# Centring and relu of the first normalisation on GpSimd, the row's scale at the eviction of the product with Wa

## The diff under test

For the first normalisation GpSimd computes the negated mean and the variance plus epsilon, then `h1 = max(x - mean, 0)` itself, and then the power that gives the row's scale `rs1`. ScalarE no longer writes `h1`. The scale is positive and belongs to the row, so it commutes with the relu and with the product: ScalarE applies it as it evicts the product with Wa, in one instruction for each graph of the pair. The shift `nm1` is no longer computed here. The power waits until the eviction of the pair before has read `rs1`. The second normalisation keeps its form.

```diff
@@ VectorE, prep_vectors
                     if t == 1:
-                        wait(dve, S["nm1_d"], c)
+                        wait(dve, S["rs1_d"], c)
+                        wait(dve, S["ng1_d"], c)
                         moments(c, xin[q.pp], bn1, mv1, S["bn1_d"], S["mv1_d"], 1)
@@ ScalarE, step
-                        a(rf[q.pp][:, :, :], psA, ACT.Copy).then_inc(S["rf_d"], 1)
+                        act.wait_ge(S["rs1_d"], c + 1)
+                        for k in range(2):
+                            last = a(rf[q.pp][:, k, :], psA[:, k, :], ACT.Copy, scale=rs1[:, k:k + 1])
+                        last.then_inc(S["rf_d"], 1)
...
-                    if t == 9 and even and prep:
-                        act.wait_ge(S["nm1_d"], c + 1)
-                        wait(act, S["h1Tp"], c)
-                        normalized(h1, xin[q.pp], rs1, nm1, S["h1_d"])
@@ GpSimd
+            def centred(f):
+
+                c = f.pair
+                pool.wait_ge(S["mv1_d"], 2 * c + 2)
+                wait(pool, S["h1_d"], 2 * c)
+                g.tensor_scalar(tt1[:, 1], mv1[:, :, 0], -1.0, None, ALU.mult).then_inc(S["ng1_d"], 1)
+                g.tensor_scalar(tt1[:, 0], mv1[:, :, 1], EPS, None, ALU.add).then_inc(S["ve1_d"], 1)
+                pool.wait_ge(S["ng1_d"], c + 1)
+                wait(pool, S["h1Tp"], c)
+                for k in range(2):
+                    g.tensor_scalar(h1[:, k, :], xin[f.pp][:, k, :], tt1[:, 1, k:k + 1], 0.0, ALU.add, ALU.max)\
+                     .then_inc(S["h1_d"], 1)
+                pool.wait_ge(S["ve1_d"], c + 1)
+                wait(pool, S["rf_d"], c)
+                g.tensor_tensor(rs1[:, :], tt1[:, 0], mhalf[:, :], ALU.pow).then_inc(S["rs1_d"], 1)
@@ GpSimd, even_step
                 if f.within(NB):
-                    deviations(f.pair, mv1, tt1, rs1, nm1, ("mv1_d", "ve1_d", "ng1_d", "rs1_d", "nm1_d"), S["h1_d"])
+                    centred(f)
```

More of the change, by code:

```diff
@@ L194, in build @@
             x_in0 x_in1 a_in0 a_in1 xp_in0 xp_in1 e_out eb_in0 eb_in1 o_out0 o_out1
-            bn1_d mv1_d rs1_d nm1_d h1_d h1Tp h1T_d rfp rf_d rfhi rfS_d rfb_d adjQ_d
+            bn1_d mv1_d rs1_d h1_d h1Tp h1T_d rfp rf_d rfhi rfS_d rfb_d adjQ_d
             adjTp adjT_d ahi adjS_d maskN_d rank_d rank_c deg_d offs_d oo_d key_d
```

## The program it belongs to

```python
h = jnp.maximum(_layernorm(x, axis=-1), 0.0)        # (x - m) / sqrt(v + eps), then relu
x = x + _L0_gnn_ref(h, adj, adj, ...)
# inside:
rf = jnp.einsum('bjd,fd->bjf', r, Wa)               # r is h
Wf = jnp.einsum('bijf,gf->bijg', ssp(g @ W1 + b1), W2) + b2
y = jnp.einsum('bjf,bijf->bif', rf, Wf * A * A)
# later: x = x + swish-graph-network(maximum(_layernorm(x), 0), adj)
```

## The kernel as it stood

| what | before |
|---|---|
| median of 3 runs | 826.38 us (826.01 to 828.27) |
| the profiled execution | 825.95 us |
| its span in the profile | 824.1 us |
| PE busy | 779.2 us, 95% |
| PEld busy | 671.0 us, 81% |
| DVE busy | 695.1 us, 84% |
| ACT busy | 673.2 us, 82% |
| POOL busy | 292.3 us, 35% |
| chain that ended last, share on PE | 90% |

### One profiled run, no edit

How to read it: one execution, slowest core, us unless ns; L and a number is a source line. 1 busy time by engine, 2 the same in 40 slices (tenths; PEclk the granted TensorE clock), 3 DMA queues, 4 the chain that set the end, 5 groups by cost and what they waited for, 6 DMA issues and landing times.

```text
span 824.1 us, 20894 instructions
## 1 busy us (share of the span) xinstructions
PE 779.2 (95%) x5638; PEld 671.0 (81%) x5638; DVE 695.1 (84%) x2929; ACT 673.2 (82%) x1377; POOL 292.3 (35%) x579
## 2 busy tenths in 40 slices
PE   3789999999999999999999999999999999999972
PEld 2578888888888888888888888888888888888762
DVE  3788888998888899888889988888998888888662
ACT  2677888888888888888888888888888888888853
POOL 3533344423334442333444233344423334431110
PEclk9999999999999999999999999999999999999995
DMA  3111111121111101111210111121021111101100
GB/s 105 48 50 39 52 60 50 34 59 60 46 50 60 56 28 59 60 43 55 59 53 31 60 60 39 57 59 55 28 60 59 49 48 53 47 25 46 53 7 13
DMA packets 46881, 40.67 MB, mean 49 GB/s; under 512 B 4784, under 2 KB 38192, under 8 KB 46768
## 3 DMA queue, kind: packets, MB, share of 16 engines
q1 hardware_dynamic: 46768, 39.35, 16.0%
HBM read 34.81 MB, written 4.52 MB: 48 GB/s over the span
## 4 chain that ended last, share of the span: by engine, by line
PE 90%; DVE 4%; ACT 2%; issue 2%; DMA 1%; POOL 0%; SPq 0%; DVEq 0%; ACTq 0%; POOLq 0%
PE psT L319 44%; PE psY L319 19%; PE psM L319 14%; PE psX L319 11%; PE psM L412 1%; PE psM L401 1%; PE psX L388 1%; DVE Q L545 1%; DVE Wsc L519 1%; DVE msg L527 1%; DMA cst<-in_packed 1%; ACT KG L768 0%; DMA eb<-edge_values 0%; ACT ex L715 0%; ACT zexp L741 0%
## 5 line engine op out<-in xcount | busy, mean ns | idle before, releaser
L319 PE MATMUL psT<-parts,Q 128*128 128x384 f32 (+1 forms) x1280 | 268.4, 332 | 10.2 <-DVE Wsc L519 5.4
L519 DVE SCALAR_TENSOR_TENSOR Wsc<-KG,cst,psT 128x128 f32<-128x128 f32 x640 | 195.1, 341 | 49.7 <-ACT KG L768 49.4
L319 PEld LDWEIGHTS psT<-wT,hid 128*128 128x128 f32 x1280 | 168.6, 190 | 56.9 <-issue 56.1
L319 PEld LDWEIGHTS psT<-parts,Q 128*128 128x128 f32 x1280 | 192.5, 191 | 24.3 <-issue 15.2
L319 PE MATMUL psT<-wT,hid 128*128 128x128 f32 x1280 | 208.0, 285 | 1.0 <-DVE msg L527 0.4
L319 PE MATMUL psY<-Wsc,msg 128*128 128x128 f32 x1280 | 196.7, 276 | 0.0
L768 ACT ACTIVATE KG<-psT 128x512 f32<-128x512 f32 x320 | 188.9, 591 | 8.2 <-PE psT L319 7.6
L527 DVE SCALAR_TENSOR_TENSOR msg<-psT,eT,KG 128x128 f32<-128x128 f32 x640 | 193.4, 343 | 1.5 <-PE psT L319 1.3
L319 PEld LDWEIGHTS psY<-Wsc,msg 128*128 128x128 f32 x1280 | 170.9, 192 | 1.6
L864 POOL TENSOR_SCALAR tt<-mv 128x2 f32<-128x2 f32 x64 | 17.6, 275 | 379.0 <-DVE mv L509 376.7
L545 DVE SCALAR_TENSOR_TENSOR Q<-iota,oo,Qend 128x640 fp32r<-128x640 f16 x128 | 124.0, 969 | 0.0
(11 more groups left out here) (89 smaller groups left out, 1134.7 us busy)
## 6 DMA issues: line engine op xcount, KB each, us to landing
eb<-edge_values SPq DMA_DIRECT2D x128, 160.0 KB, 3.1
xin<-in_x SPq DMA_DIRECT2D x32, 128.0 KB, 3.0
adjin<-in_adj SPq DMA_DIRECT2D x32, 128.0 KB, 3.0
xpost<-in_x SPq DMA_DIRECT2D x32, 128.0 KB, 2.9
out<-res SPq DMA_DIRECT2D x32, 128.0 KB, 2.8
edge_values<-erow SPq DMA_DIRECT2D x64, 5.0 KB
cst<-in_packed SPq DMA_DIRECT2D x1, 582.5 KB, 4.4
iota<-in_slots SPq DMA_DIRECT2D x1, 320.0 KB, 5.0
```

The lines of the kernel that those rows point to most:

```text
L319: return nc.tensor.matmul(o, a, b, start=start, stop=stop)
L519: v.scalar_tensor_tensor(Wsc[b.p4][:, t * P:(t + 1) * P], KG[b.p4][:, t, 0, :], tcol[:, t:t + 1], psT[:, bank(b, t), 1, :], ALU.is_equal, ...
```

## Forecast, written ahead of the run

TensorE's products were taken to bound the kernel; a start gain of 0.5 to 0.9 us once, after the second half eviction's 0.3, and nothing per step gave 826.4 - 0.7 = 825.7 us, range 823.0 to 828.0.

## Measured

Run time went down by 1.1%.

The kernel after takes 817.12 us (median of 4 runs, 816.54 to 817.18) against 826.19 us for the kernel before beside it (825.04 to 828.27). The ratio is 0.9888, with a 95% interval of 0.9873 to 0.9903: faster by 1.1%, about 9 us.

A forecast was written before the change was run, and what follows sets the result against it.

The forecast's parts named there:

- The step that failed: Pipeline between 100 and 700 us: TensorE waits 0.2 us in all, so products set each step; nothing gained per step.
- GpSimd's work for the first normalisation: GpSimd in the full pipeline: its results feed products a step later, so it lies off the path.
- The rival on the fast side: TensorE ahead of its expansions: freer ScalarE removes most of 5.4 us waiting for VectorE's masked products, to 821 us; faster, chance 0.24.
- the range of 12 to 25 us: ScalarE over 32 pairs: gains 12 us if half evictions cost like relu halves, up to some 25 if less.
- The rival on the slow side: ScalarE's longer eviction delays second hidden half and chunk copy 0.6 us per pair; TensorE 0.12, 4 us, to 830; slower, chance 0.11.
- The gain at the start: First normalisation at the start: relu ends near 10.2 instead of 11.1, eviction returns 0.3; 0.5 to 0.9 us once.
- 1.1 was estimated from the mask: GpSimd's two additions with a maximum: 1.1 us for both, estimated from the mask's 1.10 us for 256 columns.

## Review

### Why the prediction missed

**The outcome and its cause.** The kernel went from 826.19 to 817.12 us. The cause is a collision between GpSimd and VectorE that the change removed without naming it. In the kernel before, once per pair of graphs, GpSimd's subtraction in the split of adjT, the transposed adjacency (two operands of 128x256), started 0.10 us ahead of VectorE's instruction for the first half of Q, the matrix that expands the edge list (two inputs of 128x640 in SBUF), and that took 1.31 us instead of 0.88. VectorE runs without a gap from there to messages that a later expansion of TensorE waits for, so a pair took 24.0 us instead of 23.6. In the kernel after, GpSimd's relu stands ahead of the split and pushes the subtraction behind Q. The proof is the kernel before with one added wait that starts the split after that half of Q: ScalarE kept its relu and its one eviction, and the kernel took 815.89 us.

**The size follows the overlap.** With the subtraction 0.10 us ahead of Q (kernel before) Q took 1.31 us; 0.31 us ahead (the relu moved behind the split, and likewise the scale at the eviction alone with the relu on ScalarE) 1.11 us; after it 0.88 us. A pair took 24.0, 23.83 and 23.56 to 23.60 us, the kernel 826, 820 to 822, and 815 to 817 us. The stretch of Q reaches the pair nearly one for one. Among kernels with one eviction of the product with Wa, Q is 0.43 us longer and a pair 0.44 us; among those with two, Q is 0.23 us longer and a pair 0.23. So the 0.40 us per pair of the change is 0.44 from the collision less 0.04 for the second eviction. In the first three kernels Q ended 0.68 us after the subtraction did: 421.94 - 421.26 before, 420.34 - 419.66 and 418.26 - 417.58 in the other two.

In the Trainium skill, "SBUF — State Buffer", sections "SBUF: two separate sides" and "Who interferes with whom", a VectorE instruction with two SBUF inputs contends with a GpSimd instruction that reads SBUF, and the one that starts first keeps the shared ports for its whole length. The traces agree on who loses: Q grew to 1.31 us behind the subtraction; where Q came first, in the kernel after, it stayed at 0.88 us and GpSimd's cast, started inside it, grew from 0.40 to 0.61 us; with the relu moved behind the split, the relu started inside Q and grew from 1.44 to 2.01 us. They differ for a tiny operand: GpSimd's power on 128x2 began 0.15 us ahead of Q and ran for 0.72 us, and Q still took 0.88.

**The step that failed.** The prediction said that TensorE's waits between 100 and 700 us come to 0.2 us in all, so a step is as long as its products and nothing per step can be gained. That is the missed step. A step was longer than its products by what the collision cost, 0.44 us per pair. The row counts gaps between modelled ends of matmuls; in the same stretch the weight loads of the expansions idled 12.0 us. With only the split delayed that fell to 4.6 us, while the kernel became 10.7 us faster. In the kernel after it is 1.0 us, but there 5.8 us more idle time stands ahead of the small products behind the two evictions. So this idle time is a sign that something can be gained, and not its size; nor is PE's busy time, which fell by 10.6 us in the kernel after and as far, to 768.4 us, with the relu behind the split and half of the gain. The prediction also read GpSimd's work for the first normalisation only for its own results, and put it off the path. True for the results, wrong for the place: what stood behind it on GpSimd moved, and that ran against VectorE's critical instruction. Before the run, the trace had both signs: two halves of Q at 1.31 and 0.87 us in the same pair, and the subtraction 0.10 us ahead of the long one.

**The rival on the fast side** was that a freer ScalarE gives TensorE up to 5.4 us. It named a gain near the right size with the wrong cause. ScalarE lost 14.8 us of busy time, inside the range of 12 to 25 us that was worked out, and it bought nothing measurable: with all of ScalarE's work left in place and only the split delayed, the kernel was as fast (815.89 us), although the 5.4 us of waiting for VectorE's masked products grew to 6.5, and with ScalarE as free as in the kernel after but the split early again it took 822.11 us. Of two kernels that both evict once and have no collision, one with the relu on ScalarE and one without it, each took 23.56 us for a pair.

**The rival on the slow side** was the second eviction instruction. It makes the eviction 0.62 us long instead of 0.38, so it adds 0.24 us where 0.6 was allowed for, and costs TensorE 0.04 us per pair where that rival had 0.12: with one eviction and no scale a pair took 23.56 us instead of 23.60, the kernel 814.99 us. The direction held, at a third of its price per pair, about 1 us in all by the pairs and 2.1 us by the medians, where 4 were allowed for.

**The gain at the start**, forecast at 0.5 to 0.9 us behind the second eviction, came out smaller. The relu ended at 10.13 us, where 10.2 was forecast, and 0.6 us of the transpose's 0.97 us is left once the shorter transfer is taken off. But the product behind the eviction started only 0.64 us earlier (13.59 against 14.23 us), 0.28 without the transfer. Where the relu stayed on ScalarE and waited only for the negated mean, the transpose came 1.70 us earlier than before, 1.49 without that kernel's shorter transfer: what helps at the start is the shorter chain ahead of the relu, and not GpSimd. And the 0.28 us did not last: the first transpose of edge values came at 28.9 us against 29.0, and the filling then lost about 0.7 us. The start also differs from trace to trace: the transfer of the constants took 4.01 to 5.27 us in the six traces. TensorE's granted clock from 30 to 40 us, kernel before (us, busy time of each engine, PEclk, DMA share, GB/s):

```profile
30.00:40.00 10.00, 6.83 (x40) 4.85 (x39) 7.38 (x35) 6.32 (x14) 2.69 (x6) 1.00 0.24 69
```

The same stretch of the kernel after:

```profile
30.00:40.00 10.00, 8.55 (x39) 6.80 (x38) 7.64 (x36) 6.41 (x13) 2.62 (x6) 0.74 0.18 62
```

The granted clock was 1.00, which is 2.4 GHz, before, and 0.74 on average after: there it was 0.50, which is 1.2 GHz, from 29 to 35 us. TensorE was busy for 8.55 us with 39 matmuls against 6.83 us with 40. Ahead of the fall, from 26 to 28 us, it was busy for 0.82 us in the kernel after and for 1.28 us in the kernel before. The kernel with one eviction, which also has the relu on GpSimd ahead of the split, shows 0.72 there; the kernels with the split delayed, with the relu behind the split and with the relu back on ScalarE show 1.00. What makes the clock fall there was not tested. GpSimd's two relu instructions took 1.44 us for a pair where 1.1 was estimated from the mask, which hurt nothing.

### What to carry to other kernels

When work lands on GpSimd or leaves it, list what stands behind it in that queue and which VectorE instruction each of those will now meet: that order can be worth more than the work moved. Look for it by comparing the durations of one and the same instruction at its different places in the loop; a group with 0.88 us at one place and 1.31 us at the other names the collision. And a TensorE that is busy for 597.6 of 600 us, as in the kernel before from 100 to 700 us, with next to no waits, is not proof that its products set the pace: check the idle time of its weight loads and whether another engine runs without a gap up to each expansion.

### What the runs showed of the hardware

- A VectorE scalar_tensor_tensor with two SBUF inputs (128x640, float16) is held by a GpSimd subtraction of 128x256 that started before it and ends 0.68 us after that one does, though alone it takes 0.88 us; as an estimate from these two, the hold ends 0.2 us before the subtraction's record does. The order of starts decides who is stretched: Q from 0.88 to 1.31 us behind the subtraction, GpSimd's cast from 0.40 to 0.61 us behind Q.
- A GpSimd instruction on 128x2 elements in SBUF that started first (the power, 0.72 us) did not stretch it.
- GpSimd's addition with a maximum, its first operand a column, took 0.73 us for 128x128 float32, where the comparison pair with constants took 1.10 us for 128x256 with bf16 output.
- ScalarE's eviction of 128x128 from PSUM with a scale from a column took 0.37 us, one of 128x256 without it 0.38 us; two in a row took 0.62 us.
